# A score bank per key block, a context bank per head, and GpSimd as maker of some low parts

**Profiler page.** One profiled execution on the slowest core, in us unless ns is written; L12 is line 12 of the kernel. 1 busy time (PEld: TensorE's weight loads), 2 busy tenths in 40 slices (PEclk: granted clock), 3 DMA queues, 4 the chain that ended last, 5 costly groups with the idle time before them and its releaser, 6 DMA issues.

```text
span 1120.8 us, 22805 instructions
## 1 busy us (share of the span) xinstructions
PE 978.8 (87%) x7718; PEld 613.3 (55%) x7822; DVE 869.1 (78%) x1819; ACT 591.9 (53%) x1237; POOL 287.1 (26%) x409
## 2 busy tenths in 40 slices
PE   1857898998879989999989799889897998999998
PEld 1724564666554646666654545466555544666666
DVE  0778659888677599999977676988777588999994
ACT  0333225677332357777773333577651346777774
POOL 0000013555000133333330002465400032333331
PEclk9568899999989999999999899999998999999999
DMA  9600000000000000000000100000000000000000
GB/s 356 221 0 1 1 1 1 1 0 1 1 19 19 1 1 1 1 0 0 0 1 1 38 1 2 1 1 0 1 1 20 1 1 2 1 0 0 0 1 20
DMA packets 12433, 20.10 MB, mean 18 GB/s; under 512 B 1692, under 2 KB 10764, under 8 KB 11860
## 3 DMA queue, kind: packets, MB, share of 16 engines
q1 hardware_dynamic: 6976, 11.94, 3.1%
q10 hardware_dynamic: 5396, 7.35, 1.8%
HBM read 17.19 MB, written 2.10 MB: 17 GB/s over the span
## 4 chain that ended last, share of the span: by engine, by line
PE 49%; DVE 26%; ACT 9%; issue 9%; POOL 3%; ACTq 3%; DVEq 1%; POOLq 0%; another core or an unknown queue 0%
PE ps L1126 5%; PE ps L1127 5%; PE ps L1128 5%; DVE pm L989 4%; PE ps L1408 4%; DVE arena L1002 4%; PE ps L1396 3%; PE ps L1421 3%; PE ps L1397 3%; PE ps L1381 3%; PE ps L1398 3%; ACT arena L563 3%; ACTq L397 2%; DVE arena L954 2%; PE ps L1182 2%
## 5 line engine op out<-in xcount | busy, mean ns | idle before, releaser
L1002 DVE TENSOR_TENSOR arena<-arena 128x512 bf16<-128x512 f32 (+3 forms) x384 | 258.8, 680 | 34.2 <-ACT arena L563 31.7
L562 ACT ACTIVATE arena<-ps 128x512 f32<-128x512 f32 (+3 forms) x384 | 190.4, 496 | 75.5 <-PE ps L1408 72.2
L989 DVE TENSOR_REDUCE pm<-ps 128x1 f32<-128x512 f32 (+3 forms) x384 | 206.2, 549 | 17.4 <-PE ps L1384 14.5
L563 ACT ACTIVATE arena<-ps 128x512 bf16<-128x512 f32 (+3 forms) x384 | 188.7, 492 | 0.0
L1421 PE MATMUL ps<-LAT,arena 128*128 128x129 bf16 x1152 | 151.1, 220 | 3.8 <-DVE arena L1002 2.9
L1423 PE MATMUL ps<-LAT,arena 128*128 128x65 bf16 x1152 | 140.8, 192 | 0.0
L1396 PE MATMUL ps<-arena,KTH 128*128 (+4 forms) x370 | 121.2, 328 | 7.3 <-ACT arena L563 4.8
L1421 PEld LDWEIGHTS ps<-LAT,arena 128*128 128x128 bf16 x1152 | 107.3, 97 | 33.8 <-DVE arena L1002 4.1
L1397 PE MATMUL ps<-arena,KTH 128*128 (+2 forms) x372 | 121.5, 327 | 0.7
L1381 PE MATMUL ps<-KTH,arena 128*128 128x512 bf16 (+3 forms) x368 | 114.4, 325 | 8.4 <-DVE pm L989 7.0
L1398 PE MATMUL ps<-arena,KTL 128*128 (+2 forms) x372 | 120.9, 325 | 0.6
(11 more groups left out here) (224 smaller groups left out, 2105.6 us busy)
## 6 DMA issues: line engine op xcount, KB each, us to landing
arena<-wo_dram ACTq DMA_DIRECT2D x1, 2048.0 KB, 16.9
xg<-x_dram SPq DMA_DIRECT2D x4, 512.0 KB, 7.9
arena<-wqT_dram ACTq DMA_DIRECT2D x1, 2048.0 KB, 16.2
arena<-wg_dram SPq DMA_DIRECT2D x1, 2048.0 KB, 18.3
out_dram<-xg SPq DMA_DIRECT2D x4, 512.0 KB, 2.9
arena<-wgu_dram SPq DMA_DIRECT2D x1, 1376.0 KB
const<-const_dram SPq DMA_DIRECT2D x1, 1216.0 KB, 9.9
arena<-wqr_dram ACTq DMA_DIRECT2D x1, 1024.0 KB, 19.7
```

The costliest lines, as they stand in the source:

```text
L562: nc.scalar.activation(P[:, p, w0:CH], ps[:, 4 + j % 2, w0:CH], ACT.Exp)
L563: nc.scalar.activation(PH[:, p, w0:CH], ps[:, 4 + j % 2, w0:CH], ACT.Exp) \
L989: v.tensor_reduce(pm[:, par, j:j + 1], ps[:, bank, 0:w], AX.X, ALU.max, negate=True) \
L1002: v.tensor_tensor(PL[:, p, w0:CH], P[:, p, w0:CH], PH[:, p, w0:CH], ALU.subtract) \
```

**Timings so far.**

- time, median of 3 runs: 1127.27 us (1122.34 to 1128.06)
- the profiled execution's own time: 1122.61 us
- its span: 1120.8 us
- mean granted TensorE clock: 0.957
- PE busy: 978.8 us (87%), 7718 matmuls
- DVE busy: 869.1 us (78%)
- ACT busy: 591.9 us (53%)
- POOL busy: 287.1 us (26%)
- chain of waits, by engine: PE 49%, DVE 26%, ACT 9%, issue 9%, POOL 3%, ACTq 3%

**Reference program.**

```python
def _L1_attn_ref(x, wq, wkv_a, wkv_b, wo, kv_norm_w):
    B, T, D = x.shape                        # 2, 1024, 256; H = 16, KVR = 64, ROPE = 64
    ...
    q_rope = apply_rope(jnp.transpose(q_rope, (0, 2, 1, 3)), cos, sin)
    k_rope = apply_rope(k_rope_raw[:, None], cos, sin)
    kv_full = (kv_latent @ wkv_b).reshape(B, T, H, NOPE + VD)
    ...
    att = jnp.einsum('bhqd,bhkd->bhqk', qf, k) * scale
    causal = jnp.triu(jnp.full((T, T), -jnp.inf, jnp.float32), k=1)
    att = att + causal[None, None]
    att = jax.nn.softmax(att.astype(jnp.float32), axis=-1).astype(x.dtype)
    y = jnp.einsum('bhqk,bhkd->bhqd', att, v)
    y = jnp.transpose(y, (0, 2, 1, 3)).reshape(B, T, H * VD)
    return y @ wo
```

**Change tried.** Scores go round four PSUM banks (2 to 5), unit j into bank 2 + j % 4, and no longer wait for the exponentials of unit j - 2; a bank comes free with the values of its former unit, which the program order already puts ahead. The float32 exponential is written back into its score bank, from where VectorE takes it for the low part; for unit 1 of a short head and units 2 and 5 of a long one it goes to SBUF, and GpSimd makes the low part. The context of a head takes one bank, 6 or 7 by the head's parity. The product of PH with 129 columns becomes two, of 65 and 64 columns, that add into the same columns, so that GpSimd's addition goes; copying, inverting and scaling are done once a head where they were done twice. The pair is turned in bank 7 (bank 3 for the last), at unit 1 of an odd short head or unit 6 of an even long one, and the values of the next odd head wait until it has been read. The subtraction of the maximum comes ahead of the values in each unit.

```diff
-        P = cut.take(RING * CH).rearrange("p (b n) -> p b n", b=RING)
+        P = cut.take(2 * CH).rearrange("p (b n) -> p b n", b=2)
         PH = cut.take(RING * CH // 2, bf16).rearrange("p (b n) -> p b n", b=RING)
         PL = cut.take(RING * CH // 2, bf16).rearrange("p (b n) -> p b n", b=RING)
-        cv = cut.take(TPC * 130).rearrange("p (t c) -> p t c", t=TPC)
-        csum = cut.take(TPC * KVR).rearrange("p (t c) -> p t c", t=TPC)
+        cv = cut.take(TPC * 66).rearrange("p (t c) -> p t c", t=TPC)
         ctok = cut.take(TPC * 128).rearrange("p (t c) -> p t c", t=TPC)
...
+        def context_bank(par):
+            return ps[:, 6 + par, 0:TPC * 66].rearrange("p (t c) -> p t c", t=TPC)
+        def score_bank(j):
+            return 2 + j % RING
...
+        def low_on_pool(c, j):
+            return j in ((1,), (2, 5))[c]
+        def low_count(c, j, on_pool):
+            return sum(low_on_pool(c, i) == on_pool for i in range(j))
+        def low_before(n, on_pool):
+            return sum(H * low_count(i % NC, TPC * (i % NC + 1), on_pool) for i in range(n))
...
-                def context(h, par, g, pairs=None):
-                    i = (n * H + h) * 2 + g
-                    ts = slice(2 * g, 2 * g + 2)
-                    pool.wait_ge(S["cv_ready"], i + 1)
-                    nc.gpsimd.tensor_tensor(csum[:, ts], cv[:, ts, 0:64], cv[:, ts, 65:129], ALU.add) \
-                        .then_inc(S["csum_ready"], 1)
+                def context(h, par, pairs=None):
+                    i = n * H + h
                     if pairs is not None:
                         pool.wait_ge(S["ct_ready"], n * (H // 2) + pairs)
                     pool.wait_ge(S["linv_ready"], i + 1)
-                    pool.wait_ge(S["csum_ready"], i + 1)
-                    nc.gpsimd.tensor_tensor(ctok[:, ts, 64 * par:64 * par + 64], csum[:, ts],
-                                            linv[:, ts].unsqueeze(2).broadcast_to([128, 2, 64]), ALU.mult) \
+                    nc.gpsimd.tensor_tensor(ctok[:, :, 64 * par:64 * par + 64], cv[:, :, 0:64],
+                                            linv[:, :].unsqueeze(2).broadcast_to([128, TPC, 64]), ALU.mult) \
                         .then_inc(S["ctok_ready"], 1)
+                def p_low(h, j):
+                    w0, k = max(0, j - TPC * c) * 128, low_count(c, j, True)
+                    pool.wait_ge(S["ph_ready"], jn(h, j) + 1)
+                    nc.gpsimd.tensor_tensor(PL[:, j % RING, w0:CH], P[:, k, w0:CH], PH[:, j % RING, w0:CH],
+                                            ALU.subtract).then_inc(S["plp_ready"], 1)
                 def step(h, par, pairs=None):
-                    context(h - 1, 1 - par, 0, pairs)
-                    if c:
-                        context(h - 1, 1 - par, 1)
-                        diagonal_max(h + 1, 1 - par)
-                    else:
-                        diagonal_max(h + 1, 1 - par)
-                        context(h - 1, 1 - par, 1)
+                    for j in range(NJ):
+                        if low_on_pool(c, j):
+                            p_low(h, j)
+                        if c and j == 3:
+                            context(h - 1, 1 - par, pairs)
+                    diagonal_max(h + 1, 1 - par)
+                    if not c:
+                        context(h - 1, 1 - par, pairs)
...
-                    nc.scalar.activation(P[:, p, w0:CH], ps[:, 4 + j % 2, w0:CH], ACT.Exp)
-                    nc.scalar.activation(PH[:, p, w0:CH], ps[:, 4 + j % 2, w0:CH], ACT.Exp) \
+                    nc.scalar.activation(PH[:, p, w0:CH], ps[:, score_bank(j), w0:CH], ACT.Exp)
+                    full = P[:, low_count(c, j, True), w0:CH] if low_on_pool(c, j) else ps[:, score_bank(j), w0:CH]
+                    nc.scalar.activation(full, ps[:, score_bank(j), w0:CH], ACT.Exp) \
                         .then_inc(S["ph_ready"], 1)
-                def copy_context(h, g):
-                    act.wait_ge(S["pv_done"], jn(h, TPC * c + 2 * g + 1) + 1)
+                def copy_context(h, par):
+                    act.wait_ge(S["pv_done"], jn(h, NJ - 1) + 1)
                     if not (isinstance(h, int) and h == 0):
-                        act.wait_ge(S["ctok_ready"], (n * H + h - 1) * 2 + g + 1)
-                    nc.scalar.copy(cv[:, 2 * g:2 * g + 2, 0:129],
-                                   ps[:, 6 + g, :].rearrange("p (t c) -> p t c", t=2)[:, :, 0:129]) \
-                        .then_inc(S["cv_ready"], 1)
-                def context_high(pair):
+                        act.wait_ge(S["ctok_ready"], n * H + h)
+                    nc.scalar.copy(cv[:, :, 0:65], context_bank(par)[:, :, 0:65]).then_inc(S["cv_ready"], 1)
+                def context_high(pair, bank=7):
...
+                def step(h, par, pair=None, first=False):
                     for j in range(NJ):
-                        if j in (0, 2) and not first:
-                            copy_context(h - 1, j // 2)
-                        if pair is not None and j == 1:
+                        if j == 3 and not first:
+                            copy_context(h - 1, 1 - par)
+                        if pair is not None and j == (7 if c else 2):
                             context_high(pair)
                         exps(h, j)
...
                 def p_low(h, j):
                     w0 = max(0, j - TPC * c) * 128
                     p = j % RING
+                    if low_on_pool(c, j):
+                        return
                     dve.wait_ge(S["ph_ready"], jn(h, j) + 1)
-                    v.tensor_tensor(PL[:, p, w0:CH], P[:, p, w0:CH], PH[:, p, w0:CH], ALU.subtract) \
+                    v.tensor_tensor(PL[:, p, w0:CH], ps[:, score_bank(j), w0:CH], PH[:, p, w0:CH], ALU.subtract) \
                         .then_inc(S["pl_ready"], 1)
-                def invert(h, g):
-                    dve.wait_ge(S["cv_ready"], (n * H + h) * 2 + g + 1)
-                    v.reciprocal(linv[:, 2 * g:2 * g + 2], cv[:, 2 * g:2 * g + 2, 64]) \
-                        .then_inc(S["linv_ready"], 1)
...
                                 row_max(h + 1, 1 - par, u)
                         if c and not last and j == NJ - 2:
                             join_max(h + 1, 1 - par)
-                        if j in (1, 3) and not first:
-                            invert(h - 1, j // 2)
                         if j >= 1:
                             p_low(h, j - 1)
                         elif not first:
                             p_low(h - 1, NJ - 1)
-                        if pair is not None and j == 2:
+                        if j == 3 and not first:
+                            invert(h - 1)
+                        if pair is not None and j == (7 if c else 2):
                             context_low(pair)
...
                 def scores(h, j):
                     t0 = max(0, j - TPC * c)
-                    if not (isinstance(h, int) and h == 0 and j < 2):
-                        pe.wait_ge(S["ph_ready"], jn(h, j) - 1)
-                    elif j == 0:
-                        pe.wait_ge(S["qtl_ready"], n * 16 + 15)
-                    dst, key = ps[:, 4 + j % 2, t0 * 128:CH], slice(j * 128, j * 128 + 128)
+                    if isinstance(h, int) and h == 0 and j < 2:
+                        pe.wait_ge(S["qtl_ready"], n * 16 + 15 + j)
+                    dst, key = ps[:, score_bank(j), t0 * 128:CH], slice(j * 128, j * 128 + 128)
                     qh, ql = query(QTH, h, t0, TPC), query(QTL, h, t0, TPC)
                     mm(dst, KTH[:, key], qh, start=True, stop=False)
                     mm(dst, KTH[:, key], ql, start=False, stop=False)
...
                     if j == 0:
                         pe.wait_ge(S["maxd_ready"], n * H + h + 1)
                     if j >= TPC * c:
-                        mm(ps[:, 4 + j % 2, t0 * 128:t0 * 128 + 128], maskb[:, :], identb[:, :],
+                        mm(ps[:, score_bank(j), t0 * 128:t0 * 128 + 128], maskb[:, :], identb[:, :],
                            start=False, stop=False)
-                    mm(ps[:, 4 + j % 2, t0 * 128:CH], onesb[:, :],
+                    mm(ps[:, score_bank(j), t0 * 128:CH], onesb[:, :],
                        maxd[:, par, t0:TPC, :].rearrange("p t c -> p (t c)"), start=False, stop=True) \
                         .then_inc(S["st_ready"], 1)
-                def values(h, j):
-                    if j == 0 and not (isinstance(h, int) and h == 0):
-                        pe.wait_ge(S["cv_ready"], (n * H + h) * 2)
-                    pe.wait_ge(S["pl_ready"], jn(h, j) + 1)
+                def values(h, par, j, turned=None):
+                    if j == 0 and not (isinstance(h, int) and h < 2):
+                        pe.wait_ge(S["cv_ready"], n * H + h - 1)
+                    if j == 0 and turned is not None:
+                        pe.wait_ge(S["ctl_ready"], n * (H // 2) + turned)
+                    on = low_on_pool(c, j)
```

(101 more changed lines are left out.)

**Outcome.** New time over old: 0.990, so faster.

The changed kernel takes 1112.93 us (median of 4 runs, 1111.61 to 1116.06), beside 1126.80 us for the kernel before, timed with it. The ratio is 0.990, with a 95% interval of 0.9877 to 0.9923; the two medians alone would give 0.988. The forecast was 1108 us, within 1084 to 1132.

A forecast was written before the change was run, and what follows sets the result against it. VectorE (93%) and TensorE (94%) were taken as nearly fully busy in long heads. TensorE without waiting would save 0.6 us a head, about 38 us; half given back leaves 19 us over 64 heads: 1108 us, range 1084 to 1132.

The forecast's parts named there:

- Four score banks end TensorE's wait for the exponentials: Both attention loops: four banks end the wait for exponentials, which ended 18.8 us of idle time before the score weights.
- VectorE loses about 1.3 and 0.6 us a head: Long and short heads: two of eight subtractions, one of four, and the second reciprocal leave VectorE, about 1.3 and 0.6 us.
- VectorE's 93%: Long heads, kernel before: the share of a profile window in which VectorE was busy, beside 94% for TensorE.
- TensorE without waiting loses 0.6 us a head, 38 us in all: All 64 heads: if TensorE ran without waiting, each head would lose 0.6 us, about 38 us in all.
- I give back half: All 64 heads: half the TensorE gain is taken off for added costs, leaving 0.3 us a head, 19 us.
- three reasons: Heads: GpSimd's subtractions delay the maximum, its subtraction precedes the values matmuls, the turned context must leave its bank; unpriced singly.
- the strongest way to the other side: Heads: GpSimd's subtractions take 2 us, each head waits about 1 us; 10 to 20 us lost, 1142 us; slower 0.17.

**Why the prediction was right in its number, and only partly in its reasons.**

The main cause of the gain of 1.0% is that the float32 exponential stays in PSUM, so that VectorE's subtraction reads one operand from SBUF instead of two and no longer collides with GpSimd. Four kernels with the rest of the change in common show it, here as ratios to the kernel before:

| | exponentials in PSUM | exponentials in SBUF |
|---|---|---|
| GpSimd makes some low parts | 0.990 (the change) | 0.9984 (0.9967 to 1.0000) |
| VectorE makes all low parts | 0.9825 | 0.9952 |

(In the change the exponentials from which GpSimd makes low parts lie in SBUF.) The place is worth 0.8% with GpSimd's low parts and 1.3% without (1104.1 us against 1117.3), and GpSimd's low parts cost in both columns. In the second line GpSimd has the same work in both kernels, and there the 128x256 subtraction of long heads took 414 ns from PSUM and 1262 from SBUF, where it ran beside GpSimd's maximum (1226 in the kernel before). PSUM isn't simply the faster source: the 512-column form took 683 ns from SBUF in the kernel before and 688 from PSUM in the changed one. The last 0.5% (0.9952) belongs to the other parts of the change together; of these only the number of banks was tried by itself.

Where the place earns depends on what GpSimd does at that moment. In the long heads (8 key blocks) of the changed kernel the time from one head to the next hardly depends on it (for the heads in which no pair is turned 10.11 us, and 10.16 with the exponentials in SBUF): there GpSimd's low parts have moved the start of its maximum behind that of the 128x256 subtraction, which takes 425 ns from either place. In short heads (4 key blocks) the same form takes 420 ns from PSUM and 732 from SBUF, and a head without a turn 4.67 and 4.86 us.

- "Four score banks end TensorE's wait for the exponentials": this step failed as a source of time. With two banks instead of four, exponentials in SBUF in both, the kernel took 1123.2 us against 1120.6, with overlapping intervals, and two banks left only 2.2 us of that wait, of 23.7 before. The banks matter in another way: with two of them and the exponential in PSUM the time was 1171.6 us, because the scores waited for the low parts. The prediction priced the banks as relief of TensorE and left the new place of the exponential, the main cause, out of the sum.
- "VectorE loses about 1.3 and 0.6 us a head": the work went (in long heads from 9.8 to 8.7 us a head, by windows inside them), but with the exponentials in PSUM it was worth nothing. With all low parts back on VectorE the kernel was faster, 0.9825 of the time before. With the exponentials in SBUF GpSimd's share did shorten the long heads, from 10.38 and 11.01 us to 10.16 and 10.81, but the kernel as a whole was 3.3 us slower with it. VectorE's 93% held waiting inside the instructions: of the 1226 ns of one subtraction in each long head, some 800 were no work. A busy share of such an operation isn't a need for relief.
- "TensorE without waiting loses 0.6 us a head, 38 us in all": this term was too large. It rests on windows that reach out of the heads. Inside them TensorE was busy 91% in short heads (61.64 of 68 us) and 97% in long ones (126.70 of 130), which leaves 0.5 and 0.3 us a head, by the same reckoning about 25 us in all; and in long heads VectorE was busy 92%, part of it waiting. The short heads without a turn lost 0.6 to 0.7 us (5.33 to 4.67), the long ones 0.18 on average.
- "I give back half": this held in size, 13.9 us by the medians and about 11 by the ratio against the forecast of 19, and for two of its three reasons a cost was measured. The turned context of a pair of heads, which must leave the context bank before the values start, stopped TensorE for 0.9 us in every second short head and ate all that the other short head had won; turned one unit earlier, the kernel took 0.9839 of the time before, about 7 us better than the change. GpSimd's low parts, which stand ahead of the maximum, cost about 8 us (0.990 to 0.9825); how much of it by the later maximum, and how much by holding up VectorE's join of the row maxima (0.52 us instead of 0.16), is not shown. The third, the subtraction of the maximum ahead of the values, was not tried, nor was the earlier turn together with all low parts on VectorE.
- GpSimd's operations were sized well: 1157 ns for 512 columns and 914 for 384, estimated at 1.2 and 1.0 us. So the 2 us of the strongest way to the other side did not come.

That the number came near is in part luck: what earned most wasn't in the sum, and the TensorE term from which half was given back was too large. The range, up to 1132 us, also held the time before.

The interval of the change is 1.2 to 0.8%, and the profiled executions differ by 8.7 us in span. 3.1 us of that lie in the four head loops, from the first to the last maximum of each. It would be about 2.2 us more if the first step of the second loop of long heads had taken 9.46 us in the changed kernel, as in the first sequence at a granted clock of 1.00; it took 11.66 at 0.76. Another 3.6 us lie between the loops, from the last long head of the first sequence to the first short head of the second (142.1 and 138.5 us), where the granted clock was 0.95 and 0.97 for the first 48 us of the kernel before and 1.00 after. Whether the change did either stays open.

**What to carry to other kernels.**

Before work is moved from VectorE to GpSimd, look for VectorE operations of one shape whose time varies with what GpSimd does: a 128x256 subtraction of 1226 ns, where a reduction of the same size took 417, is mostly waiting. Taking one operand from PSUM removed the waiting; moving work to GpSimd only changed which operation met it, and cost 0.3 to 0.8% of the time. Price where each operand lies after a change, not only how often an operation runs. When buffers are joined (here the turned context and a head's values in one bank), follow the chain that empties the buffer through all engines and start it as early as its inputs allow: one unit earlier was worth 7 us.

**What the runs showed of the hardware that was not expected.**

VectorE's join of the row maxima, which has both operands in SBUF, didn't end before the GpSimd operation during which it was issued. Here it is in the changed kernel, VectorE's line and then GpSimd's (start, duration):

```profile
443.85 0.52 DVE L1019 TENSOR_TENSOR nm<-pm 128x4 f32<-128x4 f32 x1
```

```profile
443.44 0.92 POOL L373 TENSOR_TENSOR arena<-arena 128x384 bf16<-128x384 f32 x1 [1.95 <-ACT arena L589]
```

Four elements took 0.52 us, to 444.37, where GpSimd's subtraction ended at 444.36; without GpSimd's low parts the same operation takes 162 ns on average, with them 494. In the changed kernel a reciprocal, with one operand in SBUF, ran in its usual 0.18 us inside a GpSimd subtraction, and the 128x256 subtractions from PSUM kept their 420 ns:

```profile
429.90 0.18 DVE L1032 RECIPROCAL linv<-arena 128x4 f32<-128x4 f32 x1 [0.19 <-ACT arena L597]
```

```profile
429.67 1.15 POOL L373 TENSOR_TENSOR arena<-arena 128x512 bf16<-128x512 f32 x1 [4.21 <-ACT arena L589]
```

The Trainium skill states this on its page "SBUF — State Buffer", section "Who interferes with whom": a VectorE instruction with two SBUF inputs contends with a GpSimd instruction that reads SBUF, one with at most one such input, outside the modes that use two ports, doesn't. By that rule the subtraction should come free when one operand lies in PSUM; the traces agree, 1262 ns from SBUF and 414 from PSUM in two kernels where GpSimd does the same work. It goes both ways: GpSimd's 128x512 multiply took 1.21 us on average beside subtractions from SBUF and 1.04 us beside those from PSUM.
